# Graph attention and neighbour maximum: the far tiles in four batches of six instead of two of six and three of four

**Profiler page.** One profiled execution on the slowest core, in us unless ns is written; L12 is line 12 of the kernel. 1 busy time (PEld: TensorE's weight loads), 2 busy tenths in 40 slices (PEclk: granted clock), 3 DMA queues, 4 the chain that ended last, 5 costly groups with the idle time before them and its releaser, 6 DMA issues.

```text
span 505.0 us, 6534 instructions
## 1 busy us (share of the span) xinstructions
PE 298.8 (59%) x1984; PEld 214.5 (42%) x1984; DVE 307.6 (61%) x1197; ACT 139.3 (28%) x328; POOL 319.5 (63%) x348
## 2 busy tenths in 40 slices
PE   0968494766877679676844553402563645546384
PEld 0833241454442436353634453302452634436384
DVE  7989486987685566768687329212452635435295
ACT  1751313132552082527274321000010010101021
POOL 7964565406677767676766776774765757575640
PEclk9989586679795969797857675755765757575788
DMA  7989999936999989996267322221211212122221
GB/s 278 414 341 407 390 353 350 411 108 220 363 389 371 373 296 372 354 383 228 46 210 243 123 64 59 52 52 31 59 51 42 62 43 71 51 68 64 54 67 39
DMA packets 29313, 100.37 MB, mean 199 GB/s; under 512 B 6876, under 2 KB 14300, under 8 KB 21084
## 3 DMA queue, kind: packets, MB, share of 16 engines
q1 hardware_dynamic: 17004, 76.65, 38.7%
q0 software_dynamic: 8960, 18.94, 14.3%
q10 hardware_dynamic: 3312, 4.33, 2.4%
HBM read 93.44 MB, written 6.98 MB: 199 GB/s over the span
## 4 chain that ended last, share of the span: by engine, by line
DVE 23%; PE 23%; another core or an unknown queue 19%; issue 11%; DMA 8%; POOL 7%; ACT 4%; DVEq 2%; SPq 1%; ACTq 0%; POOLq 0%
POOL G L829 6%; PE psf L1058 6%; DVE G L1805 6%; DMA adjf<-in_adj_dram 6%; DVE OQ L1811 4%; PE psf L1298 4%; PE psf L1215 3%; DVEq L1803 2%; PE psf L1286 2%; PE psf L1160 2%; PE psf L1274 1%; DMA G<-wh_table,idx 1%; DVE stats L1358 1%; ACT h1b L984 1%
## 5 line engine op out<-in xcount | busy, mean ns | idle before, releaser
L829 POOL DMA_INDIRECT G<-wh_table,idx x140 | 144.2, 1030 | 96.3 <-issue 40.2
L856 POOL DMA_INDIRECT G<-h_table,idx x120 | 114.0, 950 | 58.8 <-issue 34.0
L1058 PE MATMUL psf<-adjf,packw 128*128 128x512 f16 x256 | 79.1, 458 | 21.5 <-ACT psf L863 13.2
L1298 PE MATMUL psf<-G,OQ 128*128 128x128 f32 x280 | 54.8, 346 | 40.8 <-DVE OQ L1783 15.4
L1805 DVE TENSOR_TENSOR_SCAN G<-adjf,G,psf 128x512 f32<-128x512 bf16 (+2 forms) x37 | 44.0, 1190 | 46.8 <-remote 31.0
L1040 ACT COPY G<-psf 128x512 f32<-128x512 f32 (+2 forms) x38 | 21.0, 553 | 168.4 <-remote 112.1
L1298 PEld LDWEIGHTS psf<-G,OQ 128*128 128x128 f32 x280 | 47.6, 250 | 46.5 <-issue 30.6
L1286 PE MATMUL psf<-identf,G 128*128 128x128 f32 x140 | 29.8, 348 | 63.0 <-DVE G L1805 57.9
L1215 PE MATMUL psf<-G,OQ 128*128 128x132 f32 x280 | 46.6, 319 | 14.4 <-issue 8.7
L1058 PEld LDWEIGHTS psf<-adjf,packw 128*128 128x128 f16 x256 | 26.0, 110 | 61.6 <-issue 27.0
L1286 PEld LDWEIGHTS psf<-identf,G 128*128 128x128 f32 x140 | 21.4, 180 | 67.6 <-DVE G L1805 49.7
(11 more groups left out here) (192 smaller groups left out, 509.1 us busy)
## 6 DMA issues: line engine op xcount, KB each, us to landing
adjf<-in_adj_dram SPq DMA_DIRECT2D x64, 1024.0 KB
adjf<-keep_table SPq DMA_DIRECT2D x3, 960.0 KB
G<-wh_table,idx POOLq DMA_INDIRECT x140
out_dram<-OQ SPq DMA_DIRECT2D x32, 64.0 KB
G<-h_table,idx POOLq DMA_INDIRECT x120
wh_table<-OQ ACTq DMA_DIRECT2D x5, 272.0 KB, 9.5
adjf<-keep_table SPq DMA_DIRECT2D x1, 832.0 KB
xsf<-in_x_dram SPq DMA_DIRECT2D x3, 256.0 KB, 6.8
```

The costliest lines, as they stand in the source:

```text
L829: pool.indirect_dma_start(G[:, plan.at[k] + b, :], None, wh_table, bass.IndirectOffsetOnAxis(ap=idx[:, n:n + 1], axis=0)).then_inc(gathere ...
L856: pool.indirect_dma_start(line_of(g, q), None, h1_table, bass.IndirectOffsetOnAxis(ap=idx[:, n0 + q:n0 + q + 1], axis=0)).then_inc(line_in ...
L1058: nc.tensor.matmul(o, packw[:, k, :], bits, start=(k == 0), stop=False)
L1298: last = nc.tensor.matmul(ps[:, 5 + i % 2, 0:P], OL[:, g % 3, q, :], Sb[:, g % 3, q * P:(q + 1) * P], start=(m in FIRSTB), stop=(m in LASTB))
```

**Starting point.**

- median of 3 runs: 510.8 us (506.57 to 510.9)
- profiled execution: 506.55 us, span 505.0 us
- GpSimd busy: 319.5 us (63%)
- VectorE busy: 307.6 us (61%)
- TensorE busy: 298.8 us (59%)
- ScalarE busy: 139.3 us (28%)
- gathers from the first table: 140, 1030 ns each, 144.2 us
- gathers from the second table: 20 and 120, 950 ns each in the larger group
- adjacency loads: 64 of 1024 KB

**Reference program.**

```python
h = jnp.maximum(_layernorm(x), 0.0)
# attention: s_src, s_dst are projections of Wh = h @ W
e = s_src[:, None, :] + s_dst[None, :, :]
e = jnp.where(e >= 0, e, 0.2 * e)
e = jnp.where(adj[:, :, None] > 0, e, NEG_INF)
attention = softmax(e, axis=1)
x = x + elu(einsum('ijh,jhd->ihd', attention, Wh))
h = jnp.maximum(_layernorm(x), 0.0)
# maximum of h over the neighbours of each node, 0 where there are none
x = x + jnp.max(jnp.where(adj != 0, h, -inf), over neighbours)
```

**Change tried.** The tiles from 20 on form two batches of six instead of three of four, so there are nine batches and rounds instead of ten. The rows of `x` are placed in the tiles in another order, so that tiles 8 to 19 hold the columns which the first four strips of the hub tile (12 blocks) refer to. `TAKE` gives the tiles of words that each round takes: rounds 4, 5 and 6 take six each (they end at tiles 19, 25 and 31, where they ended at 16, 20 and 24), and rounds 7 and 8 none. The number of blocks stays 140.

```diff
-RUNS = [(8, 0, 8), (16, 8, 4), (20, 16, 4), (24, 12, 2), (26, 20, 2), (28, 14, 2), (30, 22, 2)]
+RUNS = [(8 + 4 * i, 8 * i, 4) for i in range(3)] + [(20 + 6 * j + 2 * i, 8 * i + 4 + 2 * j, 2) for j in range(2) for i in range(3)]
...
-    cuts = [1, 2, 4, 8, 14, 20, 24, 28, tiles]
+    cuts = [1, 2, 4, 8, 14, 20, 26, tiles]
...
-        TAKE = [1, 4, 4, 3, 4, 4, 4, 4]
+        TAKE = [1, 4, 4, 4, 6, 6, 6]
         TAKE += [T - 1 - sum(TAKE)]
```

**Estimate beforehand.** GpSimd's stream of gathers was taken to set the pace: gathers ending 8 us later plus 6 us of tail made 14, cut to 10 for overlap. The forecast was 521 us, range 508 to 531, with chance 0.68 for slower by over 1%.

**Outcome.** Slower: a run takes 5.1% more time than it did.

The changed kernel takes 533.96 us (531.9 to 537.04, 10 runs) where the kernel before takes 508.04 us (505.94 to 510.9, 10 runs): a ratio of 1.0511, 95% interval 1.0474 to 1.0548. It is slower by about 26 us. The predicted direction came true; the size did not.

The account below looks back on a forecast made before the run.

Parts of the forecast that it names:

- Fewer rounds save gathers' overhead: On GpSimd in the first layer, two rounds of 18 gathers take 54 us instead of 63.1, saving about 9 us.
- The words come too late for the new takes: In round 6, full DMA engines delay adjacency up to tile 31, so the first layer's gathers end 8 us later.
- one stand before batch 7: VectorE stands still in round 6 until tile 31 is taken near 219 us; batch 7's indices come at about 240.
- The tail of a last batch of six: After the first layer's last gather, GpSimd waits for two more tiles, sums about 3 us apart: some 6 us.
- Some of the two waits may overlap: The wait for words (8 us) and the tail (6 us) make 14 us; partly overlapping, they were taken as 10 us.

**Why the prediction was right in direction and too small: the words came later than counted, and nothing overlapped.**

The main cause is the new list of takes (a take: VectorE reads a tile's packed words out of PSUM, the buffer TensorE writes to). Six tiles of words in each of rounds 4, 5 and 6 make VectorE wait 39.8 us for packed tiles instead of 5.6, and the indices of batch 7 come 28.2 us later, counted from those of batch 3. With these takes alone in the old kernel, batches and placement as they were, it took 525.58 us beside 507.86 us: 17.7 us, where the whole change cost 26. The shares do not simply add up: with takes of 4, 4, 5 and 5 tiles in the changed kernel only 10.4 of the 26 us came back, and there the rounds of five tiles still waited.

- **Fewer rounds save gathers' overhead: right in size, only in part for that reason.** The forecast was 9 us for two rounds of 18 gathers in place of three of 12. From the root (a small GpSimd instruction, L805) ahead of batch 7 to the end of the first layer's gathers it was 63.1 us before and is 54.9 us (248.82 to 303.72): 8.2 us saved. But with the new takes alone, and still three rounds of 12, the same stretch took 58.3 us. So 4.8 of the 8.2 us come without a round less, and some 3.4 are left for it.
- **The words come too late for the new takes: the step that failed most, sized at 8 us where 19.2 were measured.** The prediction held that the adjacency "can't be there", as the DMA engines are full. It had tile 31 land near 215 us and taken near 219, batch 7's indices at 240 and the first layer's gathers end near 293 (240 and two rounds of 27 make 294), 8 us late. They came at 228.46, 248.18 and 303.72. The late adjacency is real. The chain of work that ended last holds 48.1 us of adjacency loads in the changed kernel between 143 and 216 us, and none in the kernel before between 114 and 245 us (start and length in us):

```profile
143.29 18.04 DMA adjf<-in_adj_dram
163.17 16.97 DMA adjf<-in_adj_dram
202.54 13.13 DMA adjf<-in_adj_dram
```

  The DMA engines were busy until about 221 us (share 0.91 from 220 to 221, 0.66 in the next us). But the prediction gave only 4 us from landing to take, and nothing for TensorE's order. Around the last take of round 6 in the changed kernel:

```profile
217.54 0.60 PE L1059 MATMUL psf<-cnum,ones_b 1*128 1x512 f16 x1
218.07 2.57 PE L1215 MATMUL psf<-G,OQ 128*128 128x132 f32 x10
...
224.42 1.36 PE L1215 MATMUL psf<-G,OQ 128*128 128x132 f32 x10
...
226.13 1.97 PE L1058 MATMUL psf<-adjf,packw 128*128 128x512 f16 x8
228.04 0.39 PE L1059 MATMUL psf<-cnum,ones_b 1*128 1x512 f16 x1
```

  Words lie in two PSUM banks. Within half a round two tiles can be packed ahead of VectorE; a third needs the bank of the first, and its pack stands in TensorE's program behind other work, here the sums of a batch, from 218.07 to 226.13, while VectorE waits 9.52 us. Four tiles a round fit (no take waited over 1.5 us in the rounds of four of a nine-batch kernel with takes of 4, 4, 5, 5), a fifth waited 10.17 and 9.56 us there. The Trainium skill, "PSUM — Partial Sum Buffer", section "Engine vs sequencer instructions", says that matmuls start and complete in program order; the trace agrees: the pack starts only after the 40 matmuls of the sums.

  Two limits stand one behind the other, and taking away either leaves the other. With most of every second adjacency load left out from tile 14 on, the profile shows no wait of TensorE for adjacency any more between 114 and 245 us (7.9 us in the changed kernel), yet the takes still waited 30.2 us, and the kernel took 525.8 us, 1.0379 of before. With the pack put ahead of the sums the takes waited 28.9 us, and the last pack of round 6 now waited for its adjacency until 218.59; it was taken at 221.06, near the prediction's 219. The time stayed at 1.0524 of before: GpSimd's last 18 gathers took 34.3 instead of 28.0 us, behind two stalls of ScalarE whose cause stays open. Both at once was not run, and how much of the 30.2 us is the order, and how much the hand-over of a bank from VectorE through ScalarE to TensorE, was not separated.
- **Only round 6 was counted.** The prediction took the waiting as one stand before batch 7. It begins in round 4 (4.91 and 5.20 us) and goes on in round 5 (3.58, 5.46, 7.05): batch 4's indices are already 7.3 us late, batch 5's 16.2.
- **The tail of a last batch of six: longer as forecast, but by more, and not only where forecast.** The forecast was 6 us for two more tiles whose sums come 3 us apart; measured are 10.1 us between the first and the last group of gathers from the second table (38.9 against 28.7). The copies of the last batch's sums spread over 11.6 us (318.29 to 329.87) instead of 8.7 (293.63 to 302.28), only 2.9 more; 5.5 us lie ahead of the first of them and 1.8 behind the last. With ten batches, old takes and a last batch of six the tail was 8.2 us longer, 6.1 of it within the sums. GpSimd waits twice in the changed kernel, 6.73 and 5.26 us; there the second last batch has six tiles too, which was not tested by itself. TensorE also waits in the middle of the sums: ScalarE issues the stores of the batch before (324.20) ahead of the next copies of sums (325.68), and by the kernel's program these copies free the banks.

```profile
324.20 1.39 ACTq L992 DMA_DIRECT2D h_table<-h1b  x3
325.68 0.44 ACT L960 COPY ag<-psf 128x132 f32<-128x132 f32 x2 [1.52 <-issue]
326.09 1.66 PE L1215 MATMUL psf<-G,OQ 128*128 128x132 f32 x6 [3.51 <-issue]
```

- **"Some of the two waits may overlap": wrong.** The sum stood at 14 us and was cut to 10. The two lie one behind the other on GpSimd's stream, and both came in full: the gathers of the first layer end 19.2 us later (303.72 against 284.52), and the tail adds 10.1. This cost the forecast 4 us; the words' term missed by 11, the tail's by 4.

**What to carry to other kernels.**

When an engine that works in a fixed order takes what another produces through a few buffers, count how many it takes between two points at which the producer may refill: each one above the number of buffers waits until a buffer is handed back and the producer comes to it in its program. Less traffic shortened these waits here only by a quarter, from 39.8 to 30.2 us. A batch made larger at the end of a pipeline saves a round's overhead but lengthens the drain (38.9 us here instead of 28.7). Add such terms when they lie one behind the other on the same stream.

**What the runs showed of the hardware that was not expected.**

The DMA engines were full in the changed kernel (share 1.01 at 401 GB/s from 180 to 190 us), and taking much of that traffic away (170 GB/s in the same stretch) brought only some 7 us: the ratio to the kernel before fell from 1.0511 to 1.0379. A full share shows neither that the engine is all that others wait for nor that it does not matter. The Trainium skill, "DMA: Bandwidth & Descriptors", section "Specifications", states a fabric ceiling of 435 GB/s; the 401 GB/s here lie below it.

In the nine-batch kernel with takes of 4, 4, 5, 5, the fifth take of round 6 began at 208.45 us, although the pack it needed is recorded as ending at 205.50, and that of round 7 at 242.29 after a pack recorded as ending at 239.35. The profile names no releaser for either, and the cause of these 2.9 us stays open.
